# One tile per slot for the next batch's transposes of x, and a later start of its first Q and K products, in an adaLN attention kernel

## The chip, the cores and the metric

The kernel runs on one core of a Trainium2 chip. The metric is device time in microseconds (us) of one execution of the whole program. Below, PE is TensorE, DVE is VectorE, ACT is ScalarE, POOL is GpSimd, SP is SyncE, which issues the transfers.

## What is computed

The reference, cut to what matters here (batch 4, 512 tokens, width 512, 32 heads of width 16, all float32):

```python
mod = (_silu(c) @ wmod).reshape(4, 6, 1, -1)          # sa, ca, ga, sb, cb, gb
h = _layernorm(x, axis=-1) * (1 + ca) + sa
q, k, v = (h @ W.T + b for each of Wq, Wk, Wv)        # 32 heads of 16
att = softmax(causal(q @ k.T / sqrt(16)))
x = x + ga * ((att @ v) @ Wo.T + bo)
h = _layernorm(x, axis=-1) * (1 + cb) + sb
x = x + gb * ffn(h)      # h @ W_base.T + b, plus 4 LoRA experts of rank 8 weighted by a softmax router
```

The change touches only how `h` of the next batch is brought into transposed form for its Q, K and V products.

## The kernel before, in words

Attention runs as a row of 16 units, four for each batch (a unit is 8 heads). A unit has 12 slots, numbered 0 to 11, and each engine runs one function per slot (`pe_slot`, `act_slot`, `dve_slot`, `pool_slot`, `sp_slot`, called in a fixed order by `phase_a`), so every engine's order is written out by hand; semaphores tie the engines together.

In each slot PE computes, for two halves of the heads, a product whose row maximum is wanted for the next unit (L397) and the transposed scores of this unit (L415). Forms differ by slot modulo 3: 512 columns (slots 0, 3, 6, 9), 384 and 128 (1, 4, 7, 10), 256 (2, 5, 8, 11). DVE takes the maxima (L675). ACT takes the exponentials into PR (L625, `act_exp`), two a slot. POOL zeroes what the causal mask excludes, four instructions (L789, `pool_mask`), once in every third slot (2, 5, 8, 11) and ahead of anything else POOL has in that slot. A slot with a visit has more on PE (`pe_visit`): in slots 1 and 7 half of a group's attention-times-V products (L455) and the transposition of the negated maxima (L438), in slots 3 and 9 the other half and the transposition of the attention output (L466). L438 waits for the second exponential of its slot, as it writes the bank that this one reads, and also needs the negated maxima (L688). ACT copies its result out (MT, L616); in slots 2 and 8 the second half's scores wait for that copy. In slots 4 and 10 ACT copies PO out (OE, L631) ahead of the exponentials.

What is left of PE's time goes to fills: pairs of Q and K (or V) products, cut into 24 steps of two matmuls (L476 or L480) which `spread` shares out over given slots by the weights in ROOM, and singles. They use two PSUM banks, PJ, and a fill waits until the fill two before it has been read out.

In the second unit of a batch (units 1, 5 and 9), the singles are the four transposes of the next batch's normalised x, one for each block of 128 columns: x0 to x3, four 128x128 transposes each (L494). The chain behind a tile is in the slot after: ACT scales and shifts it into one of two buffers HF (L602, `act_x`, the first thing of ACT in the slot, ahead of the exponentials); DVE rounds it into HT0 (L716, `dve_aux`; the first tile of a slot between the two maxima, a second behind them); POOL takes the remainder into HT1 (L801, `pool_aux`). As HF has two buffers, ACT's instruction for x2 waits for POOL's on x0, and that for x3 for POOL's on x1 (L601). The products of the next batch's q0 and k0 follow as a pair; each quarter of their first half waits for the remainder of its tile (L526). They end in slot 2 of the next unit either way.

In `steps_at` a slot number of 12 or 14 is slot 0 or 2 of the next unit. SP loads the x of the batch after into XH at slot 8 once PE has done the fourth transpose (L915).

Of the kernel before, what the change touches and what calls it, by code (L numbers as in the profile page):

```python
# [40 lines left out]


V_PAIRS = (((1, 0, (4, 5)), (1, 2, (6, 8))), (), ((0, 0, (4, 5, 6)),), ((0, 2, (4, 5, 6)),))
X_SLOTS = {3: ((0, 0), (1, 1)), 5: ((2, 2), (3, 3))}
NORM_FIRST = ((0, 0), (0, 2), (0, 3), (0, 5), (0, 8), (0, 9), (0, 11), (1, 0))
NORM_LATER = ((-6, 2), (-6, 8), (-5, 2), (-5, 8), (-4, 2), (-4, 5), (-4, 8), (-4, 11))
GATHER_UNITS = (8, 9, 10, 11)
# [24 lines left out]
def spread(halves):  # L72


    plan = []
    for part, first in ((halves[:len(halves) // 2], 0), (halves[len(halves) // 2:], PAIR_STEPS // 2)):
        whole, done, taken = sum(ROOM[k % 3] for k, _ in part), 0, 0
        for k, half in part:
            done += ROOM[k % 3]
            upto = round(PAIR_STEPS // 2 * done / whole)  # L80
            plan.append((k, half, range(first + taken, first + upto)))
            taken = upto
    return plan


def pair_groups(o, last):


    if o < -1:
        return []  # L90
    if o < 0:
        return [((("v", (0, 0)), ("v", (0, 1))), 2, spread([(1, 0), (2, 0)])),
                ((("v", (0, 2)), ("v", (0, 3))), 4, spread([(4, 0), (5, 0)])),
                ((("q", 2), ("k", 2)), 6, spread([(8, 0), (9, 0), (10, 0), (11, 0)]))]
    u = o % FT
    if last and u:
        return []
    groups = []
    for n, (vh, tt, slots) in enumerate(V_PAIRS[u]):
        groups.append(((("v", (vh, tt)), ("v", (vh, tt + 1))), 2 * n, spread([(k, h) for k in slots for h in range(2)])))  # L100
    f = (u + 3) % FT
    slots = (8, 10, 11, 12, 14) if u else (10, 11, 12, 14)
    groups.append(((("q", f), ("k", f)), 4 if u < 2 else 2, spread([(k, h) for k in slots for h in range(2)])))
    return groups

# [27 lines left out]
def singles_at(o, k, last):  # L133
# [3 lines left out]
    if o % FT == 1 and not last and o >= 0:  # L137
        return [("x", kt, offset) for kt, offset in X_SLOTS.get(k, ())]
    if last and o >= 2:
# [4 lines left out]
def steps_at(o, k, half, last):  # L144


    return [(kinds, oo, fill_base(oo, last) + offset, n)
            for oo, kk in ((o - 1, k + SLOTS), (o, k)) for kinds, offset, plan in pair_groups(oo, last)
            for slot, h, steps in plan if (slot, h) == (kk, half) for n in steps]


def ended(o, k, last):


    if o >= 0 or k:
        o, k = (o, k - 1) if k else (o - 1, SLOTS - 1)
    else:
        return []
    out = [(kind, arg, fill_base(o, last) + offset, o) for kind, arg, offset in singles_at(o, k, last)]
    for oo, kk in ((o - 1, k + SLOTS), (o, k)):  # L160
        for kinds, offset, plan in pair_groups(oo, last):
            if plan[-1][0] == kk:
                out += [(kind, arg, fill_base(oo, last) + offset + n, oo) for n, (kind, arg) in enumerate(kinds)]
    return out
# [1487 lines left out]
```

## Time and profile before

| what | value |
|---|---|
| median of 3 runs | 584.7 us (582.77 to 585.85) |
| profiled execution: own time | 585.57 us |
| profiled execution: span of the core | 583.8 us |
| PE busy | 526.1 us, 90% |
| DVE busy | 456.6 us, 78% |
| ACT busy | 304.9 us, 52% |
| POOL busy | 181.8 us, 31% |
| mean granted clock of PE | 0.95 |

Busy time is the time in which an engine had an instruction in work; PE's ends are modelled. The granted clock is 1.00 at 2.4 GHz and 0.50 at 1.2 GHz; values between are means over a stretch in which both occurred. An idle stretch is named by what ended it.

### The profile page before, as it was taken

How to read it: one execution, taken by the hardware profiler on the slowest of the kernel's cores; microseconds unless marked ns; L12 is line 12 of the kernel's file. 1: busy time of each engine (PE TensorE's matmuls, PEld its weight loads, DVE VectorE, ACT ScalarE, POOL GpSimd, SP SyncE). 2: the span in 40 equal slices, each digit the busy share in tenths (PEclk: the TensorE clock that was granted, in tenths of full speed). 3: DMA queues.
4: the chain of work that ended last, by engine and by line, in shares of the span. 5: the costliest groups of instructions: out<-in, count | busy, mean ns of one | idle time of the engine just before them, and what ended most of it. 6: DMA issues, size and time to landing. Idle time of an engine off the chain costs nothing. (4 is left out here: it accounts for less than half of the span.)

```text
span 583.8 us, 12728 instructions
## 1 busy us (share of the span) xinstructions
PE 526.1 (90%) x4532; PEld 366.9 (63%) x4532; DVE 456.6 (78%) x1495; ACT 304.9 (52%) x607; POOL 181.8 (31%) x359
## 2 busy tenths in 40 slices
PE   2837899899999899999989999999989988999996
PEld 0526576566767567766657667744445677888884
DVE  4735978998988888988879888786754798779764
ACT  1601357676666766766657676665758032314040
POOL 2170122523232532332252232222564462333200
PEclk9977989999999999999979999996869999999999
DMA  8637081944945659458283674759855341414011
GB/s 275 243 94 115 19 99 30 173 66 67 125 60 75 88 116 127 60 73 113 45 90 62 89 102 67 95 70 240 291 175 175 71 167 21 153 12 146 17 72 74
DMA packets 48281, 62.09 MB, mean 106 GB/s; under 512 B 8824, under 2 KB 24504, under 8 KB 48218
## 3 DMA queue, kind: packets, MB, share of 16 engines
q1 hardware_dynamic: 47258, 59.96, 50.6%
q0 software_dynamic: 960, 1.31, 0.9%
q8 instruction: 37, 0.61, 0.5%
q14 instruction: 26, 0.21, 0.2%
HBM read 26.91 MB, written 8.66 MB: 61 GB/s over the span
## 5 line engine op out<-in xcount | busy, mean ns | idle before, releaser
L675 DVE CUSTOM_DVE_ANT_0 bank<-bank,tri 128x512 f32<-128x512 f32 (+3 forms) x512 | 241.1, 512 | 42.5 <-PE bank L397 38.7
L625 ACT ACTIVATE PR<-bank 128x512 f32<-128x512 f32 (+1 forms) x384 | 192.9, 528 | 76.8 <-PE bank L415 72.5
L789 POOL TENSOR_SCALAR_AFFINE_SELECT PR<-PR 128x256 f32<-128x256 f32 x256 | 97.6, 417 | 263.9 <-ACT PR L625 263.8
L415 PE MATMUL bank<-QS,KS 50*128 50x512 f32 (+3 forms) x512 | 139.7, 360 | 11.3 <-ACT PR L625 10.1
L397 PE MATMUL bank<-KS,QS 48*128 48x512 f32 (+3 forms) x512 | 143.2, 341 | 6.6 <-DVE MB L675 4.4
L476 PE MATMUL bank<-HT,WQ 64*128 64x512 f32 (+1 forms) x360 | 106.9, 403 | 2.5 <-DVE HT L1533 2.3
L476 PE MATMUL bank<-HT,WK 64*128 64x512 f32 (+1 forms) x360 | 106.1, 402 | 0.0
L397 PEld LDWEIGHTS bank<-KS,QS 48*128 48x128 f32 x512 | 89.2, 192 | 26.4 <-issue 9.3
L415 PEld LDWEIGHTS bank<-QS,KS 50*128 50x128 f32 x512 | 83.2, 193 | 28.8 <-ACT PR L625 22.5
L455 PE MATMUL bank<-PR,V 128*17 128x512 f32 (+3 forms) x1024 | 88.0, 465 | 0.0
L480 PE MATMUL bank<-WV,HT 64*128 64x256 f32 x768 | 65.0, 299 | 14.6 <-issue 10.5
L675 DVE DVE_READ_ACCUMULATOR2_ANT MB<- 128x1 f32 x512 | 71.7, 140 | 0.0
L480 PEld LDWEIGHTS bank<-WV,HT 64*128 64x128 f32 x768 | 57.0, 199 | 19.8 <-issue 13.9
L476 PEld LDWEIGHTS bank<-HT,WQ 64*128 64x128 f32 (+1 forms) x360 | 59.9, 188 | 13.8 <-PE bank L476 3.8
L476 PEld LDWEIGHTS bank<-HT,WK 64*128 64x128 f32 (+1 forms) x360 | 60.2, 188 | 2.3
L455 PEld LDWEIGHTS bank<-PR,V 128*17 128x17 f32 x1024 | 24.6, 100 | 53.6 <-issue 49.9
L1049 PE MATMUL bank<-WB,H 128*128 128x512 f32 x192 | 48.4, 402 | 0.0
L1049 PE MATMUL bank<-WO,AT 128*128 128x512 f32 x192 | 46.4, 395 | 0.0
L1049 PEld LDWEIGHTS bank<-WB,H 128*128 128x128 f32 x192 | 36.1, 193 | 7.4
L1049 PEld LDWEIGHTS bank<-WO,AT 128*128 128x128 f32 x192 | 35.4, 188 | 7.7 <-issue 0.4
L631 ACT ACTIVATE OE<-bank 128x512 f32<-128x512 f32 x32 | 19.1, 597 | 29.7 <-PE bank L466 21.2
L1360 POOL TENSOR_TENSOR X<-X,GBO 128x512 f32<-128x512 f32 x16 | 22.5, 1413 | 15.6 <-DMA X<-in_x 15.4
(132 smaller groups left out, 546.8 us busy)
## 6 DMA issues: line engine op xcount, KB each, us to landing
QS<-QE SPq DMA_DIRECT2D x88, 128.0 KB, 4.7
KS<-KE SPq DMA_DIRECT2D x88, 128.0 KB, 6.5
ao_dram<-AO SPq DMA_DIRECT2D x16, 256.0 KB, 2.8
wm_late<-in_wmod SPq DMA_DIRECT2D x8, 512.0 KB, 6.3
AON<-ao_dram SPq DMA_DIRECT2D x4, 1024.0 KB, 9.2
X<-in_x SPq DMA_DIRECT2D x16, 256.0 KB, 7.2
out<-T SPq DMA_DIRECT2D x16, 256.0 KB, 2.1
XH<-in_x SPq DMA_DIRECT2D x3, 1024.0 KB, 6.5
```

What stands on the lines that cost most here:

```text
L397: mm = nc.tensor.matmul(MX[ring_bank[entry]][:, off:off + n], QS[rows(h, 48), f, j, qb * 128:(qb + 1) * 128], KS[rows(h, 48), f, j, 0:n], ...
L415: mm = nc.tensor.matmul(ST[h][:, off:off + n], KS[rows(h, 50), f, j, i * 128:(i + 1) * 128], QS[rows(h, 50), f, j, 128 * i:L], start=True, ...
L455: mm = nc.tensor.matmul(PO[32 * h4:32 * h4 + VW, 128 * i:L], V[:, i, head, :], PR[:, gi, h4, BLK_OFF[i]:BLK_OFF[i] + L - 128 * i], start=( ...
L476: return nc.tensor.matmul(dst[:, :], W[wi][tile, kt, arg * 128:(arg + 1) * 128], HT[hi][tile, kt, :], start=start, stop=stop)
L480: return nc.tensor.matmul(dst[:, 0:256], HT[hi][tile, kt, tt * 128:(tt + 1) * 128], WV[wi][tile, kt, vh * 256:(vh + 1) * 256], start=start ...
L625: nc.scalar.activation(PR[:, gi, 2 * h + jj, FILL_OFF[s]:FILL_OFF[s] + n], ST[h][:, 0:n], ACT.Exp, scale=HD ** -0.5).then_inc(s_ex[h], 1)
L631: nc.scalar.activation(OE[:, :], PO[:, :], ACT.Copy).then_inc(s_oe, 1)
L675: last = nc.vector.tensor_tensor_reduce(out=bank_[:, off:off + n], in0=bank_[:, off:off + n], in1=tri[:, L - n:L], scale=1.0, scalar=NEG, ...
L789: last = nc.gpsimd.affine_select(out=part, in_=part, compare_op=ALU.is_ge, fill=0.0, base=0, pattern=[[0, 2], [1, 128]], channel_multiplie ...
L1049: mm = nc.tensor.matmul(dst[:, :], act_parts[hi][:, kt, tt * 128:(tt + 1) * 128], w_parts[wi][:, kt, :], start=(kt == 0 and n == 0), stop= ...
L1360: nc.gpsimd.tensor_tensor(X1[:, n % 2, tt, :], X1[:, n % 2, tt, :], GBO[:, :], ALU.add).then_inc(s_xb, 1)
```

## The change

Two tables of slot numbers change. The four transposes, which stood two each in slots 3 and 5 of units 1, 5 and 9, stand one each in slots 4, 5, 6 and 8. In the same units the pair q0/k0 begins in slot 10 and no longer in slot 8; other units keep their slots. Nothing is computed otherwise, no instruction is added or removed, and SP's order is as before.

```diff
-X_SLOTS = {3: ((0, 0), (1, 1)), 5: ((2, 2), (3, 3))}
+X_SLOTS = {4: ((0, 0),), 5: ((1, 1),), 6: ((2, 2),), 8: ((3, 3),)}
...
-    slots = (8, 10, 11, 12, 14) if u else (10, 11, 12, 14)
+    slots = (8, 10, 11, 12, 14) if u > 1 else (10, 11, 12, 14)
```

ACT before, in unit 1, from the output copy of slot 4 on (HF is an x tile, PR with 512 or 256 columns the exponentials, MT the copy of the transposed maxima):

```order
L631 ACTIVATE OE<-bank 128x512
L602 ACTIVATE HF<-bank,modT 128x512 x2
L625 ACTIVATE PR<-bank 128x512 x2
L625 ACTIVATE PR<-bank 128x256 x2
L602 ACTIVATE HF<-bank,modT 128x512 x2
L625 ACTIVATE PR<-bank 128x512 x4
L616 ACTIVATE MT<-bank 32x128
L625 ACTIVATE PR<-bank 128x256 x2
```

ACT now, from the same place:

```order
L631 ACTIVATE OE<-bank 128x512
L625 ACTIVATE PR<-bank 128x512 x2
L602 ACTIVATE HF<-bank,modT 128x512
L625 ACTIVATE PR<-bank 128x256 x2
L602 ACTIVATE HF<-bank,modT 128x512
L625 ACTIVATE PR<-bank 128x512 x2
L602 ACTIVATE HF<-bank,modT 128x512
L625 ACTIVATE PR<-bank 128x512 x2
L616 ACTIVATE MT<-bank 32x128
L625 ACTIVATE PR<-bank 128x256 x2
L602 ACTIVATE HF<-bank,modT 128x512
```

The exponentials of slot 4 have moved ahead of x0, x3 behind those of slot 8, and between two tiles there are now exponentials.

POOL in the same unit: a mask is a run of four L789, so that x16 ends with the mask of slot 5; HT<-HF,HT is a remainder.

```order
-L789 AFFINE_SELECT PR<-PR 128x2x128 x12
-L801 TENSOR_TENSOR HT<-HF,HT 128x512 x2
+L789 AFFINE_SELECT PR<-PR 128x2x128 x16
+L801 TENSOR_TENSOR HT<-HF,HT 128x512 x3
 L789 AFFINE_SELECT PR<-PR 128x2x128 x4
-L801 TENSOR_TENSOR HT<-HF,HT 128x512 x2
-L789 AFFINE_SELECT PR<-PR 128x2x128 x36
+L801 TENSOR_TENSOR HT<-HF,HT 128x512
+L789 AFFINE_SELECT PR<-PR 128x2x128 x32
```

Before, the remainders of x0 and x1 stood ahead of the mask of slot 5; now all of them stand behind it.

PE before, from the transposition of the maxima at the end of slot 7 through slot 8 to its last fill (HT,WQ and HT,WK are the two matmuls of a pair's step):

```order
L438 MATMUL bank<-ident,NM 32x128
L397 MATMUL bank<-KS,QS 128x256
L415 MATMUL bank<-QS,KS 128x256
L476 MATMUL bank<-HT,WQ 128x512
L476 MATMUL bank<-HT,WK 128x512
L476 MATMUL bank<-HT,WQ 128x512
L476 MATMUL bank<-HT,WK 128x512
L397 MATMUL bank<-KS,QS 128x256
L415 MATMUL bank<-QS,KS 128x256
L476 MATMUL bank<-HT,WQ 128x512
L476 MATMUL bank<-HT,WK 128x512
L476 MATMUL bank<-HT,WQ 128x512
```

PE now, from the same place to the start of slot 9:

```order
L438 MATMUL bank<-ident,NM 32x128
L397 MATMUL bank<-KS,QS 128x256
L415 MATMUL bank<-QS,KS 128x256
L397 MATMUL bank<-KS,QS 128x256
L415 MATMUL bank<-QS,KS 128x256
L494 MATMUL bank<-ident,XH 128x128 x4
L397 MATMUL bank<-KS,QS 128x512
```

Slot 8 has lost its four steps, of two matmuls each, and has gained the transposes of x3. The four steps have gone to later slots: two to slot 10 and one each to slots 0 and 2 of the next unit.

## Rows read from the trace of the kernel before

**Rows 1.** Page, part 5: L415, with PE's idle time before it

```profile
L415 PE MATMUL bank<-QS,KS 50*128 50x512 f32 (+3 forms) x512 | 139.7, 360 | 11.3 <-ACT PR L625 10.1
```

**Rows 2.** PE's waits, 95 to 115 us: us in total, times, longest

```profile
PE bank L415 <- ACT PR L625: 2.1, 2, 1.5
```

**Rows 3.** PE in order of time, unit 1: start, us, line, [idle <-releaser]

```profile
99.39 1.29 PE L494 MATMUL bank<-ident,XH 128*128 128x128 f32 x8
100.61 0.44 PE L397 MATMUL bank<-KS,QS 48*128 48x384 f32 x1
...
102.13 0.39 PE L415 MATMUL bank<-QS,KS 50*128 50x256 f32 x1 [0.56 <-ACT PR L625]
...
106.71 0.44 PE L415 MATMUL bank<-QS,KS 50*128 50x384 f32 x1 [1.49 <-ACT PR L625]
...
108.83 0.28 PE L438 MATMUL bank<-ident,NM 128*32 128x128 f32 x1
...
109.26 0.40 PE L476 MATMUL bank<-HT,WK 64*128 64x512 f32 x1
...
109.73 0.28 PE L415 MATMUL bank<-QS,KS 50*128 50x256 f32 x1
...
110.31 0.39 PE L397 MATMUL bank<-KS,QS 48*128 48x512 f32 x1
...
112.97 0.44 PE L397 MATMUL bank<-KS,QS 48*128 48x384 f32 x1
```

**Rows 4.** ACT in order of time, unit 1, slots 4 to 8

```profile
99.65 0.60 ACT L631 ACTIVATE OE<-bank 128x512 f32<-128x512 f32 x1 [0.38 <-PE bank L466]
100.15 1.44 ACT L602 ACTIVATE HF<-bank,modT 128x512 f32<-128x512 f32 x2
101.47 1.94 ACT L625 ACTIVATE PR<-bank 128x512 f32<-128x512 f32 x4
103.75 0.78 ACT L602 ACTIVATE HF<-bank,modT 128x512 f32<-128x512 f32 x1 [0.34 <-POOL HT L801]
105.39 0.78 ACT L602 ACTIVATE HF<-bank,modT 128x512 f32<-128x512 f32 x1 [0.87 <-POOL HT L801]
106.07 2.26 ACT L625 ACTIVATE PR<-bank 128x512 f32<-128x512 f32 x4
109.15 0.27 ACT L616 ACTIVATE MT<-bank 32x128 fp32r<-32x128 f32 x1 [0.82 <-PE bank L438]
```

**Rows 5.** POOL in order of time, unit 1

```profile
102.38 1.27 POOL L801 TENSOR_TENSOR HT<-HF,HT 128x512 fp32r<-128x512 f32 x1 [3.79 <-DVE HT L716]
...
105.25 1.66 POOL L789 TENSOR_SCALAR_AFFINE_SELECT PR<-PR 128x256 f32<-128x256 f32 x4
```

**Rows 6.** DVE in order of time, unit 1: the casts of x0 and x1

```profile
101.88 0.42 DVE L716 CAST HT<-HF 128x512 fp32r<-128x512 f32 x1
...
102.94 1.00 DVE L716 CAST HT<-HF 128x512 fp32r<-128x512 f32 x1
```

**Rows 7.** Busy time by stretch: PE, PEld, DVE, ACT, POOL, then PE's clock

```profile
107.00:110.30 3.30, 3.30 (x36) 2.05 (x35) 3.30 (x14) 2.09 (x6) 2.44 (x2) 1.00 1.07 136
...
115.00:121.60 6.60, 6.60 (x67) 4.56 (x66) 5.71 (x25) 4.06 (x10) 1.48 (x4) 1.00 0.19 61
...
200.00:227.00 27.00, 25.20 (x265) 16.76 (x265) 24.50 (x91) 18.41 (x38) 10.48 (x23) 1.00 0.72 119
...
297.00:303.50 6.50, 6.50 (x38) 3.96 (x40) 4.26 (x15) 2.63 (x6) 3.14 (x5) 0.51 0.89 102
```

**Rows 8.** PE in order of time, units 5 and 9: the places of 106.71, 110.31, 112.97

```profile
201.82 0.44 PE L415 MATMUL bank<-QS,KS 50*128 50x384 f32 x1 [1.49 <-ACT PR L625]
...
297.00 0.69 PE L415 MATMUL bank<-QS,KS 50*128 50x384 f32 x1 [1.49 <-ACT PR L625]
...
303.15 0.52 PE L397 MATMUL bank<-KS,QS 48*128 48x512 f32 x1
...
305.63 0.44 PE L397 MATMUL bank<-KS,QS 48*128 48x384 f32 x1
```

## The prediction

> **What bounds the kernel now.** I read the engines' busy shares first: PE is busy nine tenths of the span, so time can only come from PE's idle stretches, its clock, or its work. The change leaves the work alone. Then the costliest groups: before the scores PE was idle 11.3 us, 10.1 of it until an exponential of ACT had ended [rows 1]. The list of PE's waits in the second unit puts 2.1 us of the 10.1 there, in two waits [rows 2]; the longer is again 1.49 us in units 5 and 9 [rows 8], so that the three units hold about 6.2 us of it. PE's instructions in order of time say where: 0.56 us in slot 5 and 1.49 us in slot 7 [rows 3]. 2.05 us a unit, 6.15 us in all, is the most that a better order can take from PE's idle time there.
>
> ACT's rows tell why. After the output copy at 99.65 it does x0 and x1 (1.32 us to the next start) ahead of slot 4's exponentials, and PE's scores of slot 5 wait for these. Then x2 waits 0.34 us and x3 0.87 us for POOL's remainders of x0 and x1, with the exponentials of slots 6 and 7 queued behind x3; the last of these frees PE at 106.71 [rows 3, 4]. Behind slot 8 PE is the bound: from 115.0 to 121.6 it is busy all 6.60 us, DVE 5.71 and ACT 4.06 [rows 7].
>
> **The order, part by part, for unit 1.** PE in slot 3 loses two tiles (99.39 to 100.61, 1.22 us [rows 3]) and starts slot 4 at 99.39. That is work moved, not saved; what counts is when PE reaches the start of slot 9, which was 110.31.
>
> ACT first, with the intervals of its rows [rows 4]: the copy OE starts at 99.65 and leaves ACT free at 100.15. Exponentials of slot 4: four in a row took 2.26 us, so 0.565 each, to 101.28. x0: 0.66 (half of 1.32), to 101.94. Two exponentials of 256 columns in slot 5 at some 0.36 (one is 0.38 alone), to 102.66. Their scores are there in time, as PE is two tiles ahead.
>
> POOL next. The mask of slot 5 now stands ahead of the remainder of x0, and cannot start before 102.7. It takes 1.66 us here, 1.48 when POOL has it alone [rows 5, 7]; by the shorter it ends at 104.2, and the remainder of x0 at 1.27 ends at 105.5. x2 on ACT waits for it: 0.10 us passed between the end of a remainder (102.38 + 1.27) and the start at 103.75 [rows 4, 5], so x2 starts at 105.6 and frees ACT at 106.3. ACT's own queue would have been there at 102.66 + 0.66 (x1) + 1.13 (slot 6) = 104.45: the wait of x2 on POOL is 1.15 us, as long as both waits of today together (1.21), but one. One exponential of slot 7 later, at 106.9, L438 can run.
>
> PE's own work up to L438: 108.83 - 99.39 = 9.44, less the 2.05 of waits, less x3, which now follows (0.61, half of the 1.22) = 6.78, or 106.2. So ACT ends last and L438 moves from 108.83 to 106.9. Then the second exponential of slot 7 (107.45) and the copy MT (0.27 [rows 4], so 107.75), for which the second half of slot 8's scores waits; about 0.25 us for that half, 0.6 for x3, and slot 9 starts at 108.6. Gain at slot 9: 1.7 us.
>
> Against it stand the four steps taken out of slot 8: two took 0.47 us (109.26 to 109.73 [rows 3]), four 0.93. They are paid in slots 10, 0 and 2, where PE has no idle time to hide them [rows 7]. Net 1.7 - 0.93 = about 0.8 us a unit. This is the upper value. The lower one: if the mask takes 1.66, each of some six hand-overs between engines costs another 0.05 to 0.1, and DVE is held up as told next, slot 9 starts at 109.05 and the net is 0.3. I take 0.6 a unit, 1.8 us in all; the ends are 0.9 and 2.4.
>
> DVE: the cast of x1 falls beside POOL's remainder of x0. Alone the cast of x0 took 0.42 us; that of x1, which started at 102.94, ended with POOL's remainder (102.38 + 1.27 = 103.65) and 0.3 us more, 1.00 us in all [rows 5, 6]. So x1 may keep DVE to 105.6, with the second maximum of slot 6 behind it, to 106.3; PE needs that bank only in slot 8. The Trainium skill, "GPSIMD Engine Reference", the table of its specifications, has the SBUF interface shared with VectorE and names contention with DVE instructions in a 2-port mode. By that rule other DVE instructions with two SBUF operands might be held as well; the maxima, which read a bank, would not, and the sum stays.
>
> The pair's start: it needs x2 and x3 read out of their banks, which ACT does in slot 9 at about 109.4 while PE is in its visit until about 111.3; x3's remainder follows the mask of slot 8 and is wanted only in slot 11. Nothing waits. SP's load of the batch after now waits for x3 in slot 8, some 1.5 us earlier than 110.3, since all of it moves forward; it is read a unit later.
>
> **The clock.** In unit 9 the granted clock is 0.51 from 297.0 to 303.5 [rows 7], that is 1.2 GHz, and it fell right behind the 1.49 us wait [rows 8]. In units 1 and 5 it stayed at 1.00, 2.4 GHz, behind the same wait [rows 7]. The price: from 297.00 to slot 9 at 303.15 is 6.15 us, where unit 1 took 3.60 (106.71 to 110.31), and slot 9 itself 2.48 against 2.66 [rows 3, 8]: 2.55 - 0.18 = 2.4 us. With 0.6 us less idle time in each unit, and none of its pieces longer than about 0.7 us, I expect no fall there. 585.57 - 1.8 - 2.4 = 581.4 for the profiled execution, rounded to 581.3. That execution lies 0.9 us above the median of 584.7; the lowest run, 582.77, lies 2.8 below it, about one such fall, so the runs shown probably differ by it.
>
> **The rivals.**
> A fall of the clock remains somewhere in the three units, or comes at another place, since the shift moves everything behind unit 1: 585.57 - 1.8 = 583.8, on the median 582.9; I say 583.3. For it: one wait of 1.49 us has had two outcomes in three units [rows 7, 8].
> The order gains nothing: POOL's mask and remainder ahead of x2 eat all that is won at slot 4. For it: 1.15 us of wait against 1.21 before. Against it: PE is past slots 6 and much of 7 by then. With the fall in unit 9 also staying: 584.7 to 585.6.
> Slower: idle pieces now sit between short groups of matmuls and transposes over slots 4 to 8, and the clock falls in all three units, not one: two more at 2.4, less 1.8, is 588.6. It decides from the second additional fall; one alone would give 586.2. The Trainium skill, "TensorE: Matmul & The Clock Gate", "A second HAM failure mode: psum-queue depth-cycling", tells of a kernel whose frequent short idle times between groups of matmuls made the clock go down and up again; by that rule this rival would be the forecast. The trace has both: the same waits left the clock at 1.00 twice and brought it down once [rows 7].
>
> **How the numbers follow.** Forecast (order gain and no fall) 0.42; a fall stays 0.30; no gain 0.17; slower by the clock 0.11. What a measurement can tell from no change is about 0.5%, 2.9 us: below 581.8 is faster, above 587.6 slower. Four fifths of the forecast's chance lies below 581.8, and a little of the second case's: 0.39. Slower gets 0.09, the rest is 0.52. Range 579.5 to 586.0; the forecast's own is 579.5 to 582.8.
>
> **What would show it.** In the profile of the changed kernel: L494 in groups of four; ACT's x2 waiting about 1.1 us for POOL, x3 not; PE's longest wait in these units before L438 or the scores of slot 7 and under 0.8 us; from the end of slot 3's visit to slot 9 about 9.2 us and no longer 10.9; slots 10, 0 and 2 longer by 0.46, 0.23 and 0.23 us; granted clock 1.00 in unit 9. The forecast is wrong if L438 runs later than 7.9 us behind the visit, if slots 9 to 11 show new waits of PE, or if the clock is 0.50 in any of the three units.

## The result

The changed kernel took 578.44 us (median of 6 runs, 574.94 to 582.24), the kernel before 584.73 (6 runs beside it, 582.44 to 591.03): a ratio of 0.9894, 95% interval 0.9856 to 0.9931. It is faster, by 6.3 us, where 3.4 were forecast, and it lies below the range. Timed again in another set of runs it took 580.07 against 586.48, ratio 0.9875 (0.9846 to 0.9903). Each ratio in this text, and the median of 60 runs further down, is worked out from fast runs alone (one execution of the kernel before took 609.05 us at a mean granted clock of 0.817), so that a ratio is not quite the quotient of the medians beside it.

From the page of the changed kernel, part 2's row of PE's granted clock in 40 slices of 14.3 us, and the row of part 5 that answers to [rows 1], with that of the other waiting product:

```profile
PEclk9968899999999999999999999986979998999999
...
L397 PE MATMUL bank<-KS,QS 48*128 48x512 f32 (+3 forms) x512 | 142.5, 339 | 6.4 <-DVE MB L675 5.6
L415 PE MATMUL bank<-QS,KS 50*128 50x512 f32 (+3 forms) x512 | 138.1, 355 | 5.9 <-ACT PR L625 4.0
```

PE waited 10.1 us for exponentials ahead of its scores and waits 4.0 now: the 6.1 us of the three units are gone, to the tenth. The row of the clock reads 9 in every slice of units 1, 5 and 9. Behind the place in unit 9 where the kernel before has its fall, the busy time by stretch (columns as in [rows 7]) has the clock at 1.00:

```profile
289.00:300.00 11.00, 10.36 (x98) 6.90 (x96) 10.02 (x38) 7.15 (x15) 6.94 (x11) 1.00 0.89 108
```

What took the place of the waits is in PE's instructions in order of time, unit 1 of the changed kernel; these rows answer to [rows 3]:

```profile
95.79 0.44 PE L397 MATMUL bank<-KS,QS 48*128 48x384 f32 x1
...
97.67 0.38 PE L397 MATMUL bank<-KS,QS 48*128 48x256 f32 x1 [0.18 <-DVE MB L675]
...
100.77 0.44 PE L397 MATMUL bank<-KS,QS 48*128 48x384 f32 x1 [0.28 <-DVE MB L675]
...
103.12 0.27 PE L438 MATMUL bank<-ident,NM 128*32 128x128 f32 x1 [0.65 <-ACT PR L625]
...
104.12 0.66 PE L494 MATMUL bank<-ident,XH 128*128 128x128 f32 x4
104.71 0.50 PE L397 MATMUL bank<-KS,QS 48*128 48x512 f32 x1
...
107.16 0.44 PE L397 MATMUL bank<-KS,QS 48*128 48x384 f32 x1
```

The 2.05 us of two waits have become 1.11 us of three, the longest 0.65 before L438. ACT and POOL beside it, answering to [rows 4, 5]:

```profile
97.40 0.79 ACT L602 ACTIVATE HF<-bank,modT 128x512 f32<-128x512 f32 x1
...
101.71 0.78 ACT L602 ACTIVATE HF<-bank,modT 128x512 f32<-128x512 f32 x1 [1.29 <-POOL HT L801]
102.39 1.07 ACT L625 ACTIVATE PR<-bank 128x512 f32<-128x512 f32 x2
```

```profile
98.81 1.57 POOL L789 TENSOR_SCALAR_AFFINE_SELECT PR<-PR 128x256 f32<-128x256 f32 x4 [3.92 <-ACT PR L625]
100.35 1.27 POOL L801 TENSOR_TENSOR HT<-HF,HT 128x512 fp32r<-128x512 f32 x1
```

x2 waits 1.29 us (1.15 forecast) for the remainder of x0, which stands behind the mask, and L438 waits for the exponential behind x2. It is the first of slot 7's two exponentials in time, not the second as the words on the kernel before have it: the two behind x2 run from 102.39 to 103.46, and L438 starts at 103.12. The prediction counted one exponential there, as the trace does.

L438 runs twice a unit, in slots 1 and 7, and is not moved by the change, so its starts are milestones. The table gives, for each profiled execution, the start of the first one (it transposes unit 0's maxima) and three steps: in unit 1 from slot 1 to slot 7, on to slot 1 of unit 2, on to its slot 7; then the sum of the three in units 1, 5 and 9. A star marks a sum in which PE's granted clock fell to 0.50. The experiments E1 to E9 follow below.

| profile | first L438 | steps in unit 1 | unit 1 | unit 5 | unit 9 |
|---|---|---|---|---|---|
| before | 58.27 | 13.72, 11.29, 11.16 | 36.17 | 36.16 | 38.28* |
| E1, before again | 57.67 | 13.72, 11.29, 11.16 | 36.17 | 36.16 | 38.39* |
| E9, before a third time | 59.04 | 13.71, 11.29, 11.15 | 36.15 | 38.52* | 37.40* |
| changed | 54.68 | 11.71, 11.80, 11.36 | 34.87 | 34.83 | 34.97 |
| E5, changed again | 58.35 | 11.70, 11.78, 11.39 | 34.87 | 34.88 | 34.97 |
| E2, pair alone | 58.73 | 13.74, 11.76, 11.38 | 36.88 | 36.84 | 39.15* |
| E3, x in 4, 5, 6, 6 | 58.21 | 13.35, 12.69, 11.14 | 37.18* | 37.04* | 35.72 |
| E4, x2 behind the exponentials | 54.67 | 10.99, 12.35, 11.38 | 34.72 | 34.71 | 34.94 |
| E6, x in 3, 4, 5, 6 | 57.52 | 12.30, 11.48, 11.14 | 34.92 | 34.96 | 34.66 |
| E7, E6 and POOL's remainder first | 57.42 | 13.46, 11.60, 11.15 | 36.21* | 36.36* | 36.14* |
| E8, E6 and x3 late | 56.60 | 11.59, 11.80, 11.17 | 34.56 | 34.54 | 34.27 |

The two spans differ by 583.8 - 573.2 = 10.6 us. The table sets this apart: 3.6 before the first L438, where the two kernels have the same instructions, 1.30 in unit 1, 1.33 in unit 5, 3.31 in unit 9, and 1.3 between unit 9 and the last L438, in the last batch, where the clock falls in every profile, at other places each time; small differences of both signs make up the rest. The order gives 1.3 us in units 1 and 5. In unit 9 it gives less. No profile of the kernel before is without a fall there; with the two steps of 13.72 and 11.29 that its other units have, and its own third one of 10.91, it would take 35.9 (an estimate), and the changed kernel takes 34.97: about 0.95. The step in which the moved steps are paid takes 12.14 us there and 11.80 in unit 1. In a unit without a fall a step repeats to 0.05 us from one profile of a kernel to the next.

### The profile page after: what moved, and what is told of

The parts are those of the page before. It is cut to its first block and busy times, and to the rows that moved or that the text cites. A ratio compares the mean times of both kernels' runs of the same rounds, so it can differ in the third digit from the quotient of the medians.

```text
span 573.2 us, 12728 instructions
## 1 busy us (share of the span) xinstructions
PE 520.3 (91%) x4532; PEld 364.0 (63%) x4532; DVE 454.0 (79%) x1495; ACT 303.2 (53%) x607; POOL 181.7 (32%) x359
## 5 line engine op out<-in xcount | busy, mean ns | idle before, releaser
L675 DVE CUSTOM_DVE_ANT_0 bank<-bank,tri 128x512 f32<-128x512 f32 (+3 forms) x512 | 241.1, 512 | 38.7 <-PE bank L397 34.6
L789 POOL TENSOR_SCALAR_AFFINE_SELECT PR<-PR 128x256 f32<-128x256 f32 x256 | 97.8, 417 | 267.6 <-ACT PR L625 267.6
L415 PE MATMUL bank<-QS,KS 50*128 50x512 f32 (+3 forms) x512 | 138.1, 355 | 5.9 <-ACT PR L625 4.0
L476 PE MATMUL bank<-HT,WQ 64*128 64x512 f32 (+1 forms) x360 | 105.0, 400 | 2.8 <-DVE HT L1533 2.7
L397 PEld LDWEIGHTS bank<-KS,QS 48*128 48x128 f32 x512 | 87.6, 190 | 27.4 <-DVE MB L675 10.0
L476 PE MATMUL bank<-HT,WK 64*128 64x512 f32 (+1 forms) x360 | 104.3, 399 | 0.0
L415 PEld LDWEIGHTS bank<-QS,KS 50*128 50x128 f32 x512 | 82.1, 190 | 20.9 <-ACT PR L625 13.9
L455 PE MATMUL bank<-PR,V 128*17 128x512 f32 (+3 forms) x1024 | 86.2, 457 | 0.0
L675 DVE DVE_READ_ACCUMULATOR2_ANT MB<- 128x1 f32 x512 | 72.0, 141 | 0.0
L455 PEld LDWEIGHTS bank<-PR,V 128*17 128x17 f32 x1024 | 24.4, 99 | 52.3 <-issue 48.5
```

The lines of the kernel that those rows point to most:

```text
L397: mm = nc.tensor.matmul(MX[ring_bank[entry]][:, off:off + n], QS[rows(h, 48), f, j, qb * 128:(qb + 1) * 128], KS[rows(h, 48), f, j, 0:n], ...
L415: mm = nc.tensor.matmul(ST[h][:, off:off + n], KS[rows(h, 50), f, j, i * 128:(i + 1) * 128], QS[rows(h, 50), f, j, 128 * i:L], start=True, ...
L455: mm = nc.tensor.matmul(PO[32 * h4:32 * h4 + VW, 128 * i:L], V[:, i, head, :], PR[:, gi, h4, BLK_OFF[i]:BLK_OFF[i] + L - 128 * i], start=( ...
L476: return nc.tensor.matmul(dst[:, :], W[wi][tile, kt, arg * 128:(arg + 1) * 128], HT[hi][tile, kt, :], start=start, stop=stop)
L675: last = nc.vector.tensor_tensor_reduce(out=bank_[:, off:off + n], in0=bank_[:, off:off + n], in1=tri[:, L - n:L], scale=1.0, scalar=NEG, ...
L789: last = nc.gpsimd.affine_select(out=part, in_=part, compare_op=ALU.is_ge, fill=0.0, base=0, pattern=[[0, 2], [1, 128]], channel_multiplie ...
```

## The experiments

**E1 and E9. The kernel before, unchanged, profiled again.**

> The kernel before, unchanged, profiled a second time. Theory 1: the 3.6 us by which the changed kernel's profile is ahead before unit 1 is start-up scatter, and the fall of PE's clock in unit 9 is chance: then the first L438 stands anywhere between 54 and 59 us here, L438 of slot 7 stays 13.7 us behind the one of slot 1 in units 1 and 5, and the same in unit 9 unless the clock falls there (then 15.1). Rival: the lead before unit 1 belongs to the change, and here the first L438 stands at 58.3 +- 0.3 again. Time 583 to 586 by both.

> The kernel before, profiled a third time, and the kernel above timed beside it. Theory: L438 steps of 13.7, 11.3 and 11.2 in units 1 and 5; in unit 9 the clock falls behind the 1.49 us wait in most executions, so 15.1 again. Rival: the falls in unit 9 so far were chance, and this profile has 13.7 there or has the fall in unit 1 or 5.

Medians 585.09 (10 runs) and 585.43 (10 runs), where the runs beside them had 586.57 and 585.72. In units without a fall the steps came out again to 0.02 us. The first L438 stood at 57.67 and 59.04, and E5 below had it at 58.35 with the changed kernel: the lead of 3.6 us is scatter of the start-up, and E1's rival is out. The fall in unit 9 came in all three profiles of this kernel, and in the third one in unit 5 as well, so that E9's theory and its rival are each right in part; the step in its unit 9 was 14.78, not 15.1. From that profile, PE in order of time at the wait of slot 7 in unit 5, and the busy time of the engines (PE, PEld, DVE, ACT, POOL, then PE's clock) in two stretches:

```profile
202.69 0.68 PE L415 MATMUL bank<-QS,KS 50*128 50x384 f32 x1 [1.50 <-ACT PR L625]
```

```profile
206.00:212.50 6.50, 6.50 (x57) 4.30 (x51) 3.46 (x11) 3.16 (x7) 1.49 (x4) 0.77 0.80 190
296.00:306.00 10.00, 8.49 (x55) 4.79 (x55) 8.58 (x30) 5.63 (x12) 6.94 (x9) 0.83 1.04 118
```

The matmul behind the wait already takes 0.68 us where unit 1 has 0.44 [rows 3]. Unit 5 gives the price of a fall by itself, as the same profile's unit 1 and the other profiles' unit 5 have none: 38.52 - 36.16 = 2.36 us; the working in the prediction gave 2.4. Against the estimate of 35.9 without a fall, those in unit 9 cost 2.4, 2.5 and 1.5 us. So a fall costs about what was said, at most, but an execution of this kernel has more than one of them at times: four in three profiles. That unit 5 was spared in the first profile was chance.

**E5. The changed kernel, unchanged, profiled again.**

> The changed kernel, unchanged, profiled a second time. Theory: the step from L438 of slot 1 to that of slot 7 is 11.7 us in units 1, 5 and 9 again and the three L438 steps from there add to 34.9 (36.2 before); no fall of the clock in unit 9. The first L438 stands anywhere from 54 to 59. Rival (the lead before unit 1 is the change's): 54.7 +- 0.3 again.

Measured 580.07 us. The steps came out again to 0.05 us and no unit had a fall; the first L438 stood at 58.35, so the rival is out.

**E2. The pair's start alone.**

```diff
 X_SLOTS = {3: ((0, 0), (1, 1)), 5: ((2, 2), (3, 3))}
-    slots = (8, 10, 11, 12, 14) if u else (10, 11, 12, 14)
+    slots = (8, 10, 11, 12, 14) if u > 1 else (10, 11, 12, 14)
```

> Only the pair's later start (slot 10); the transposes stay in slots 3 and 5. Theory: steps are moved, not saved, and slot 8 is bound by PE: L438 of slot 7 stays 13.7 us behind slot 1's, slot 8 gets 0.9 us shorter and slots 10, 0 and 2 the same 0.9 longer, total 0 +- 0.3 a unit, median within 1 us of before. Rival: moving steps into slots in which PE also waits a little hides some of them, 0.3 to 0.5 us a unit, 1 to 1.5 in all.

Measured 589.64 us (4 runs) against 586.57, ratio 1.0123 (1.0027 to 1.022). The theory and the rival were both wrong: the unit became 0.7 us longer (36.88 against 36.17), 2.1 in the three. PE in order of time, from L438 of slot 7 to the start of slot 10:

```profile
109.83 0.28 PE L438 MATMUL bank<-ident,NM 128*32 128x128 f32 x1
...
111.03 0.50 PE L397 MATMUL bank<-KS,QS 48*128 48x512 f32 x1
...
113.84 0.44 PE L397 MATMUL bank<-KS,QS 48*128 48x384 f32 x1
```

Slots 8 and 9 take 4.01 us here. Before they took 112.97 - 108.83 = 4.14 [rows 3], with the four steps, priced at 0.93, in them; in the changed kernel they take 107.16 - 103.12 = 4.04, with the transposes of x3 in them. These are three different loads of PE in nearly one length. ACT and PE in the same stretch show what sets it:

```profile
110.15 0.27 ACT L616 ACTIVATE MT<-bank 32x128 fp32r<-32x128 f32 x1 [0.82 <-PE bank L438]
110.50 0.84 ACT L625 ACTIVATE PR<-bank 128x256 f32<-128x256 f32 x2
```

```profile
110.56 0.35 PE L415 MATMUL bank<-QS,KS 50*128 50x256 f32 x1
...
111.39 0.52 PE L415 MATMUL bank<-QS,KS 50*128 50x512 f32 x2
```

ACT copies out what L438 has written (MT). The second half of slot 8's scores, at 110.56, waits for that copy; its exponential ends at 110.50 + 0.84 = 111.34; and the first scores of slot 9, at 111.39, wait for this exponential. From there to slot 10 it is 2.45 us (113.84 - 111.39), and just as long before (from 110.52) and in the changed kernel (from 104.71). From L438 to these scores it is 1.56 us here; 1.69 before, where two of the four steps stand ahead of the second half's scores; and 1.59 in the changed kernel, where the transposes of x3 fill the time in which PE would wait. So the way over MT and the exponential sets slots 8 and 9 here, and in the other two kernels PE's own work is through no more than 0.13 us later than this way allows. Taking the four steps out of them saves 0.13 us of 0.93, and putting x3 in costs 0.03. The steps are paid later with some 0.83 (9.47 us from slot 10 on in the changed kernel, 8.64 before), which makes the 0.7 of this run. I had argued that removing the steps shortens slot 8 by their full 0.93 and that x3 there costs 0.6.

**E3. The transposes spread otherwise: x0 in slot 4, x1 in 5, x2 and x3 in 6; pair as before.**

```diff
-X_SLOTS = {3: ((0, 0), (1, 1)), 5: ((2, 2), (3, 3))}
+X_SLOTS = {4: ((0, 0),), 5: ((1, 1),), 6: ((2, 2), (3, 3))}
```

> The transposes spread, x0 in slot 4, x1 in slot 5, but x2 and x3 both in slot 6; the pair starts in slot 8 as before. Theory: ACT's x3 then stands ahead of slot 7's exponentials and waits for POOL's remainder of x1, which ended 0.9 us behind the start of L438 in the changed kernel; L438 of slot 7 comes 1.4 to 1.8 us later than there (13.1 to 13.5 us behind slot 1's), and the gain over before is 0.2 to 0.6 us a unit. Rival: getting the first two tiles out of the way of slot 4's exponentials is the whole gain, and this kernel has it all: L438 at 11.7 to 12.0.

Measured 586.26 us (10 runs), ratio 1.0046 (0.9999 to 1.0092). L438 came at 13.35, as the theory had it, but the unit did not gain: 37.18 and 37.04. PE at L438 of slot 7, and the stretch from there on:

```profile
108.37 0.27 PE L438 MATMUL bank<-ident,NM 128*32 128x128 f32 x1 [2.29 <-ACT PR L625]
```

```profile
108.30:112.00 3.70, 3.63 (x21) 2.59 (x25) 1.93 (x6) 1.78 (x5) 2.67 (x6) 0.59 0.94 120
```

Nearly all of PE's listed idle time in this unit has become one wait of 2.29 us, and the clock is 0.59 behind it. In unit 9, where it did not fall, the sum is 35.72 against 34.97 in the changed kernel: 0.75 us worse, by the wait of x3 for the remainder of x1. So clearing the way of slot 4's exponentials is not the whole gain; the second pair of tiles has to be spread too. That it was the gathering of the idle time in one wait that brought the clock down in units 1 and 5 is not shown: unit 9 has the same wait and no fall.

**E4. The changed kernel with x2 behind the exponentials of slot 7 on ACT.**

```diff
             for kind, arg, fill, oo in ended(o, k, last):
-                act_aux(act, b, kind, arg, fill, oo)
+                if kind != "x" or k != 7:
+                    act_aux(act, b, kind, arg, fill, oo)
             if o >= 0:
                 act_exp(act, b, o, k)
+            for kind, arg, fill, oo in ended(o, k, last):
+                if kind == "x" and k == 7:
+                    act_aux(act, b, kind, arg, fill, oo)
```

> The changed kernel with one more edit: in slot 7 ACT does the exponentials first and x2 behind them. Theory: the 0.65 us wait of L438 hangs on x2, which waits 1.3 us for POOL; with it gone L438 comes 0.6 us earlier (11.1 behind slot 1's) and the time drops by 1.5 to 2 us against the changed kernel's 578.4. Rival: DVE's maxima are the next bound and take 0.4 of the 0.6 back: at most 0.6 us in all.

Measured 578.69 us (10 runs), ratio 0.9917 (0.9878 to 0.9956); against the changed kernel's 578.44 and 580.07 no difference. L438 came 0.72 earlier (10.99), and 0.55 of it came back in the next step. The rival held. PE in the slot behind L438:

```profile
104.82 0.28 PE L438 MATMUL bank<-ident,NM 128*32 128x128 f32 x1
...
105.80 0.38 PE L397 MATMUL bank<-KS,QS 48*128 48x256 f32 x1 [0.38 <-DVE MB L679]
```

(L679 is the line L675 of the other kernels, four lines further down.) As soon as ACT no longer holds L438, DVE's maxima do hold slot 8: the two chains are within half a microsecond of each other. DVE's first maximum of slot 7 starts 12.12 us behind L438 of slot 1 in both kernels (10.99 + 1.13 here, 11.71 + 0.41 in the changed one), whatever ACT does.

**E6. One transpose a slot, in slots 3, 4, 5 and 6; the pair in slot 8 as before.**

```diff
-X_SLOTS = {3: ((0, 0), (1, 1)), 5: ((2, 2), (3, 3))}
+X_SLOTS = {3: ((0, 0),), 4: ((1, 1),), 5: ((2, 2),), 6: ((3, 3),)}
```

> One transpose a slot in slots 3, 4, 5 and 6, and the pair in slot 8 as before. x0's remainder now stands ahead of the mask of slot 5, x1's behind it, and x3 in slot 7 waits for x1's. Theory: POOL's mask and remainder set L438: 12.3 +- 0.3 us behind slot 1's (13.72 before, 11.71 changed), but the four steps stay in slot 8, where they cost little, so the rest of the unit is as before: gain over before 1.2 to 1.6 us a unit, the same total as the changed kernel. Rival: x3 ahead of slot 7's exponentials makes it as slow as with slots 4, 5, 6 (L438 at 13.35, and the clock falls in unit 1).

Measured 576.88 us (4 runs), ratio 0.9825 (0.9792 to 0.9858), beside the changed kernel's 580.07 (0.9875, 0.9846 to 0.9903): ahead of it in the same set of runs, though the intervals overlap. The units add to 34.92 and 34.96, the same as the changed kernel's, by another way: L438 is 0.6 later, slots 8 and 9 take 4.32 us and not 4.04, and nothing is paid for steps behind them. Only unit 9 is 0.3 shorter. The three units together differ by 0.2 us, so they do not hold the 3.2 us between the two medians. The theory held, with L438 at 12.30 and 1.25 us a unit. ACT and POOL in unit 1:

```profile
105.11 0.78 ACT L602 ACTIVATE HF<-bank,modT 128x512 f32<-128x512 f32 x1 [1.19 <-POOL HT L801]
```

```profile
102.29 1.49 POOL L789 TENSOR_SCALAR_AFFINE_SELECT PR<-PR 128x256 f32<-128x256 f32 x4 [0.21 <-ACT PR L625]
103.75 1.27 POOL L801 TENSOR_TENSOR HT<-HF,HT 128x512 fp32r<-128x512 f32 x1
```

The same chain of mask, remainder, tile and exponential sets L438, one tile later. That the change's gain needs the move of the pair is thereby refuted: the pair had to move only because x3 stood in slot 8.

**E7. The same, with POOL's remainder of x1 ahead of the mask of slot 5.**

```diff
+            for kind, arg, fill, oo in ended(o, k, last):
+                if kind == "x" and k == 5:
+                    pool_aux(pool, b, kind, arg, fill, oo)
             if k % 3 == 2 and o >= 0:
                 pool_mask(pool, b, o, k)
             for kind, arg, fill, oo in ended(o, k, last):
-                pool_aux(pool, b, kind, arg, fill, oo)
+                if kind != "x" or k != 5:
+                    pool_aux(pool, b, kind, arg, fill, oo)
```

> The same with one more edit: in slot 5 POOL does the remainder of x1 ahead of the mask. Theory: x3 no longer waits, L438 comes as soon as PE and DVE allow, 11.5 to 11.9 behind slot 1's, the steps in slot 8 stay: gain over before 1.8 to 2.2 us a unit, 2 us in all better than the changed kernel (576.5). Rival: the later mask delays the attention-times-V products of slot 7, which wait for it: L438 at 12.3 as without the edit.

Measured 577.97 us (6 runs), ratio 0.9834 (0.9801 to 0.9867). Neither theory holds. ACT's wait is gone, but L438 came at 13.46. DVE and PE in unit 1 say why, and the busy time behind it:

```profile
105.12 0.90 DVE L686 TENSOR_SCALAR NM<-MB 128x16 fp32r<-128x16 f32 x1
106.05 0.32 DVE L688 SCALAR_TENSOR_TENSOR NM<-MB,NM 128x16 fp32r<-128x16 f32 x1
106.30 0.69 DVE L675 CUSTOM_DVE_ANT_0 bank<-bank,tri 128x512 f32<-128x512 f32 x1
```

```profile
107.10 0.53 PE L397 MATMUL bank<-KS,QS 48*128 48x384 f32 x1 [0.84 <-DVE MB L675]
107.67 2.34 PE L455 MATMUL bank<-PR,V 128*17 128x512 f32 x16
```

```profile
107.00:109.00 2.00, 1.90 (x12) 0.67 (x16) 2.00 (x9) 0.95 (x2) 1.85 (x3) 0.58 1.10 138
```

The negated maxima, 16 columns, took 0.90 us, and POOL's remainder now falls beside them (0.17 in the changed kernel, where it does not); the maximum behind came late, PE waited 0.84 us for it, and the clock fell in all three units of this profile. Of the 13.46, 1.07 us are the fall itself: the 16 products of L455 took 2.34 us and not 1.27. Without it L438 would stand at 12.4 (an estimate), which is the rival's number but not its cause: L455 shows no wait for the mask. The profiled execution ran 583.53 us; four of the six runs, at a mean clock of 0.955 or more, have a median of 576.93, and two, at 0.944, lie near 583.

**E8. E6 with x3 behind the exponentials of slot 7 on ACT.** The edit is that of E4, made to the kernel of E6.

> One transpose a slot in slots 3 to 6, the pair in slot 8, and in slot 7 ACT does the exponentials ahead of x3. Theory: L438 no longer waits (0.65 us) and comes 11.7 us behind slot 1's; but x3 is read out later, and the pair's start in slot 8 and the half of slot 8's scores behind MT wait for it: 0.4 to 0.6 us comes back in the next step, so the three L438 steps add to 34.8 +- 0.2 and the median is within 1 us of the kernel without the edit (576.9). Rival: PE's wait for L438 was all that was left, and the gain of 0.65 a unit stays: 575.

Measured 578.24 us (6 runs), ratio 0.9876 (0.9833 to 0.9918). L438 came 0.7 earlier and 0.3 came back, so the unit is 34.56, 0.36 shorter than with E6; the theory said that all of it but a tenth or so comes back, and the rival that none does. What took the 0.3 back was not the pair's start or MT, as the theory had it, but DVE, as in E4: its first maximum of slot 7 starts 12.7 us behind L438 of slot 1 with and without the edit (11.59 + 1.14, 12.30 + 0.41). In the time the gain is lost in the scatter. No version tried is beyond doubt faster than the changed kernel; E6 has the lowest median.

## Why the prediction was wrong, step by step

The direction and most of the mechanism were as forecast: ACT freed for slot 4's exponentials, x2 waiting once for POOL's mask and remainder, L438 as the place where it shows, the clock's fall gone from these units. The time was outside the range because the order's term was half of what it should have been and the clock's was somewhat too small.

- *L438 from 108.83 to 106.9, gain 1.93.* Measured 2.01 (13.72 against 11.71). PE's start of slot 4 to L438 is 7.33 us where the working had 7.5. Right.
- *From L438 to slot 10 as in slots 8 and 9 before, with x3 in and the steps out, so that slot 9 starts only 1.7 ahead.* Slot 9 started 1.90 ahead (104.71 against 110.31, less the lead of 3.70 at L438 of slot 1) and slot 9 itself was 0.21 shorter. This step was wrong. The working charged 0.6 us for x3 and took PE's own work for what sets these slots; without the steps they are set by the way over MT and the exponential, and x3 costs 0.03 there, as E2 shows. By the working's upper value a unit gained 0.77; this makes it 1.18.
- *Four steps paid with 0.93.* Slots 10 to 2 took 9.47 us against 8.64: 0.83. Nearly right; with it the unit gains 1.28.
- *The choice of 0.6 a unit.* This is the term that was mis-sized most. I had worked out 0.8 from rows and then went down to 0.6, on account of hand-overs of 0.05 to 0.1 us for which no row stood. Measured 1.30 and 1.33 in units 1 and 5, outside my own ends of 0.3 and 0.8, and about 0.95 in unit 9. Three units give 3.6 us, not 1.8: 1.8 us of the miss.
- *One fall of the clock, 2.4.* The price was about right (1.5 to 2.5), the count was not: four falls in three profiles of the kernel before, none in two of the changed one. That is 2.9 us on average, not 2.4. Measured directly, the three units together took 110.6, 110.7 and 112.1 us before and 104.7 twice in the changed kernel, 6.4 less on average. The medians over all sets of runs, 585.6 (60 runs) and 579.2 (10), differ by 6.4 too, with mean granted clocks of 0.948 and 0.954.
- *The starting point.* The forecast subtracts its terms from the profiled execution's 585.57, which lies 0.9 us above the median that the result is compared with. This made the forecast gain 3.4 where the terms add to 4.2.
- *The rival in which the order gains nothing* had the wait of x2 right (1.29 us, against 1.21 for both waits before) and what follows from it wrong: only 0.65 us of it reached PE, before L438.
- *The rival that made the kernel slower by more falls* did not come, but what it feared can happen: in E3 and E7 the clock fell in units 1 and 5 where the kernel before mostly has none, at waits of 2.29 and 0.84 us. The Trainium skill, "TensorE: Matmul & The Clock Gate", "A second HAM failure mode: psum-queue depth-cycling", tells of short idle times between groups of matmuls that bring the clock down. E7 agrees as far as one wait can show it (a fall behind 0.84 us), the changed kernel does not, with three waits of 0.18, 0.28 and 0.65 us at full clock.
- *The forecast that less idle time and shorter pieces mean no fall* held for the changed kernel in all six units, and in the nine of E4, E6 and E8, whose longest waits are 0.38, 0.65 and 0.2 us. As a rule it is not shown: E7's unit 1 has one wait of 0.84 us listed in slots 3 to 8, less than the changed kernel's 1.11 in all, and falls.

What stays open: why the same wait of 1.5 us brings the clock down in one unit and not in another of the same execution, and why the moved steps cost 0.3 us more in unit 9. By the number of falls alone, a forecast of the time of one run is uncertain by some 2 us for each.

## What to carry to other kernels

Where a step is moved out of a slot, ask first whether the slot was bound by the engine that gives it up: a stretch in which that engine reads as fully busy may still have room. Follow the chain over the other engines through the slot (here MT, scores, exponential, scores) and compare its length with the work that is taken out; a run with the step removed then shows it. If the trace gives a value from rows, do not shade it by costs for which there is no row. Count how often a chance event (here a fall of the clock) occurs in several executions before pricing it once; one profile showed one fall where three showed four.

## What the runs showed of the hardware

Under one kernel the granted clock fell behind equal waits in some units and not in others, from one execution to the next; of the runs of the kernel before with a clock on record beside the experiments, those at a mean of 0.954 or more have a median of 580.4 us (11 runs), those from 0.9495 to 0.9535 one of 584.5 (14 runs). A DVE cast or tensor_scalar from SBUF to SBUF took longer beside POOL's tensor_tensor of 1.27 us, and ended with it or up to 0.3 us behind it: the cast of 512 columns took 1.33 us beside it and 0.42 alone in the changed kernel, the 16-column NM 0.90 in E7 and 0.17 in the changed kernel; a cast beside POOL's mask took 0.46. The start-up of the same kernel, up to its first L438, scattered by 3.7 us (54.68 and 58.35).
